# A four-layer decoder stack: query product issued earlier in two attentions, square moved in the last, two DVE waits dropped in the first

### What does this kernel compute?

```python
x = x + _L0_xattn_ref(_layernorm(x), ctx, ctx, ...)   # logits + a position term from a cumulated sigmoid
x = x + _L0_ffn_ref(_layernorm(x), ...)
x = x + _L1_xattn_ref(_layernorm(x), ctx, ctx, mask_Bx1xS2_bf1, ...)             # masked
x = x + _L1_ffn_ref(_layernorm(x), ...)
x = x + _L2_xattn_ref(_layernorm(x), ctx, ctx, mask_SxS2_bk0, mask_BxS2_bk1, ...)  # masked
x = x + _L2_ffn_ref(_layernorm(x), ...)
x = x + _L3_xattn_ref(_layernorm(x), ctx, ...)        # heads of q and k normalised one by one
x = x + _L3_ffn_ref(_layernorm(x), ...)

# a masked attention
q = (Q @ Wq + bq).reshape(B, S, H, dk).transpose(0, 2, 1, 3)
k = (K @ Wk + bk).reshape(B, S, H, dk).transpose(0, 2, 1, 3)
v = (V @ Wv + bv).reshape(B, S, H, dk).transpose(0, 2, 1, 3)
scores = jnp.einsum('bhqd,bhkd->bhqk', q, k) / jnp.sqrt(jnp.float32(dk))
scores = jnp.where(m, scores, jnp.float32(-1000000000.0))
out = jnp.einsum('bhqk,bhkd->bhqd', jax.nn.softmax(scores, axis=-1), v)

# the last attention
q = layernorm(q, ln_g, ln_b)   # over the 8 dimensions of a head
k = layernorm(k, ln_g, ln_b)
```

### Which lines change?

Masked attentions (layers 1 and 2): `project_qv` is split. The query's product gets a semaphore of its own, `q_mm`, and is issued in the pass before, behind the last `turn`, one sample further ahead. The value's product keeps its place behind the scores. VectorE copies the turned tokens (`leave_tokens`) before `leave_keys` and `residual` instead of behind them. ScalarE's `leave_query` waits for `q_mm`. Last attention (layer 3): `square_heads(k + 3)` on ScalarE stands right behind the last exponentials, ahead of two copies. First attention (layer 0): VectorE no longer waits for its own second and third mask ahead of the first two shifts; the waits for the first mask and for the shift before stay. In the masked attentions `copy_turned(k + 1, 2)` on ScalarE moves behind `leave_values(k + 2)`, which now waits for `qv_mm` itself.

```diff
-                def project_qv(k):
+                def project_q(k):
 
                     pe.wait_ge(xT_copied, n0 + k + 1)
-                    pe.wait_ge(ctx_in, 16 * (n0 + k + 1))
                     pe.wait_ge(q_ready, n0 + k)
                     pe.wait_ge(vst_ready, n0 + k)
-                    nc.tensor.matmul(p_q, wq(l, 0), xbT[:], start=True, stop=True)
+                    nc.tensor.matmul(p_q, wq(l, 0), xbT[:], start=True, stop=True).then_inc(q_mm, 1)
+
+                def project_value(k):
+
+                    pe.wait_ge(ctx_in, 16 * (n0 + k + 1))
+                    pe.wait_ge(q_ready, n0 + k + 1)
                     nc.tensor.matmul(p_v, ctxb[:], wq(l, 2), start=True, stop=True).then_inc(qv_mm, 1)
...
                         if left > 2:
-                            project_qv(k + 2)
+                            project_value(k + 2)
...
                         if left > 1:
                             turn(k + 1, 3)
+                        if left > 3:
+                            project_q(k + 3)
...
                 def leave_query(k):
 
-                    act.wait_ge(qv_mm, n0 - B + k + 1)
+                    act.wait_ge(q_mm, n0 - B + k + 1)
...
                             for r in range(QUADS):
                                 exponentiate(k + 1, r)
-                            copy_turned(k + 1, 2)
                         if left > 2:
                             leave_values(k + 2)
                         if left > 1:
+                            copy_turned(k + 1, 2)
                             copy_turned(k + 1, 3)
...
                             exponentiate(k + 1, QUADS - 1)
+                        if left > 3:
+                            square_heads(k + 3)
+                        if left > 1:
                             copy_turned(k + 1, 2)
                         if left > 2:
                             leave_values(k + 2)
-                        if left > 3:
-                            square_heads(k + 3)
...
                         if i == 0:
                             dve.wait_ge(xr_moved, k + 1)
-                            at(k, MASKS[1])
                         elif i == 1:
                             mask(2)
-                            at(k, MASKS[2])
                         at(k, SHIFTS[i - 1] if i else MASKS[0])
...
                             dve.wait_ge(xT_mm, n0 + k + 4)
+                            leave_tokens(k + 3)
                         if left > 2:
                             leave_keys(k + 2)
                         if not first:
                             residual(k)
-                        if left > 3:
-                            leave_tokens(k + 3)
                         if not first:
                             sums(k)
```

More of the change, by code:

```diff
@@ L239, in bass_decoder_stack @@
         qk_used = sem("qk_used")
+        q_mm = sem("q_mm")
         tab_mm = sem("tab_mm")
@@ L722, in attention @@
                     turn_tokens7(0)
-                    project_qv(0)
+                    project_q(0)
+                    project_value(0)
                     project_k7(0)
@@ L727, in attention @@
                     turn_tokens7(1)
+                    project_q(1)
                     for r in range(QUADS - 1):
@@ L1089, in leave_values @@
                         act.wait_ge(v4_ready, n0 + k)
+                        if l in MASKED:
+                            act.wait_ge(qv_mm, n0 - B + k + 1)
                     elif follows(l, k, 2):
@@ L1451, in leave_tokens @@
                     if follows(l - 1, k):
-                        dve.wait_ge(qv_mm, n0 - B + k)
+                        dve.wait_ge(q_mm, n0 - B + k)
                     V.tensor_copy(xbT[:], p_xT7).then_inc(xT_copied, 1)
```

### What did one profiled run look like?

How to read it: one execution, slowest core, us unless ns; L and a number is a source line. 1 busy time by engine, 2 the same in 40 slices (tenths; PEclk the granted TensorE clock), 3 DMA queues, 4 the chain that set the end, 5 groups by cost and what they waited for, 6 DMA issues and landing times. The chain is left out here.

```text
span 2974.0 us, 67779 instructions
## 1 busy us (share of the span) xinstructions
PE 2516.1 (85%) x22988; PEld 1951.1 (66%) x22988; DVE 2095.0 (70%) x3939; ACT 1626.1 (55%) x4127; POOL 351.6 (12%) x812
## 2 busy tenths in 40 slices
PE   4787888878788749997999997998857777799999
PEld 3565655656555536676999995666435556699997
DVE  6999999999999878885111116887878876533333
ACT  3666666666666427774344434776137776344443
POOL 0000000000000001112000000111025554000000
PEclk9898898989889769997999998999879998899999
DMA  2000000000000000000000000000000000000001
GB/s 88 2 3 2 2 3 2 3 2 3 2 2 3 1 2 9 9 9 15 8 14 7 15 0 4 9 10 8 0 7 14 14 14 14 4 11 11 11 11 32
DMA packets 41865, 28.04 MB, mean 9 GB/s; under 512 B 8656, under 2 KB 37840, under 8 KB 41808
## 3 DMA queue, kind: packets, MB, share of 16 engines
q1 hardware_dynamic: 41808, 27.29, 3.1%
HBM read 25.18 MB, written 2.10 MB: 9 GB/s over the span
## 5 line engine op out<-in xcount | busy, mean ns | idle before, releaser
L1815 DVE SCALAR_TENSOR_TENSOR X<-pb,expert_space,X 128x128 f32<-128x128 f32 x768 | 216.3, 344 | 585.7 <-PE pb L964 585.3
L1105 ACT ACTIVATE attention_space<-pb,nmax 128x128 f32<-128x128 f32 x2048 | 559.2, 416 | 69.6 <-DVE nmax L1439 59.7
L1289 ACT ACTIVATE expert_space<-pb,expert_space 128x512 f32<-128x512 f32 x512 | 324.3, 687 | 469.1 <-PE pb L953 446.5
L650 PE MATMUL pb<-cst,attention_space 128*128 128x128 f32 x2048 | 376.1, 313 | 177.0 <-ACT attention_space L1105 176.1
L964 PEld LDWEIGHTS pb<-expert_space 128*128 128x128 f32 x4096 | 484.5, 192 | 33.4 <-DVE X L1815 18.6
L964 PE MATMUL pb<-expert_space 128*128 128x128 f32 x4096 | 485.9, 275 | 19.4 <-ACT expert_space L1289 19.4
L1391 DVE COPY_PREDICATED attention_space<-attention_space 128x1552 f32<-128x1552 uint8 (+2 forms) x192 | 447.7, 2332 | 7.7 <-DVE attention_space L1382 1.8
L650 PEld LDWEIGHTS pb<-cst,attention_space 128*128 128x128 f32 x2048 | 250.6, 156 | 282.5 <-ACT attention_space L1105 266.5
L953 PE MATMUL pb<-XTs,w1s 128*128 128x512 f32 x1536 | 395.8, 402 | 1.0 <-POOL w1s L504 1.0
L953 PEld LDWEIGHTS pb<-XTs,w1s 128*128 128x128 f32 x1536 | 277.4, 189 | 53.0 <-issue 2.1
L1446 DVE TENSOR_REDUCE nmax<-pb 128x4 f32<-128x512 f32 x384 | 238.5, 683 | 45.8 <-PE pb L696 36.1
(11 more groups left out here) (223 smaller groups left out, 3792.6 us busy)
## 6 DMA issues: line engine op xcount, KB each, us to landing
ctxb<-ctx_t SPq DMA_DIRECT2D x128, 64.0 KB, 1.7
expert_space<-f_w SPq DMA_DIRECT2D x16, 256.0 KB, 2.7
expert_space<-f_w SPq DMA_DIRECT2D x32, 128.0 KB, 2.0
ctxv<-ctx_t SPq DMA_DIRECT2D x32, 64.0 KB, 1.7
out<-X SPq DMA_DIRECT2D x8, 256.0 KB, 2.4
wat<-attn_w SPq DMA_DIRECT2D x1, 768.0 KB
attention_space<-iota_in SPq DMA_DIRECT2D x1, 516.0 KB, 6.0
wf<-f_w SPq DMA_DIRECT2D x1, 512.0 KB
```

The lines of the kernel that those rows point to most:

```text
L650: t = nc.tensor.transpose(pbank[4 + r % 2][:, j * S:(j + 1) * S], prob[:, QH * r + j, :], ident)
L1105: e = nc.scalar.activation(prob[:, h, :], src, ACT.Exp, bias=nmax[:, h:h + 1])
L1289: nc.scalar.activation(hT[g % 2][:, c, :], pbank[(g * nch + c) % H_BANKS][:, :], ACT.Gelu, bias=b1b[p][:, c:c + 1]).then_inc(e_gelu, 1)
L1815: a = V.scalar_tensor_tensor(X[:, b, :], pbank[4 + g % Y_BANKS][:, t * D:(t + 1) * D], WGT[:, bass.ds(2 * pair + (b * n + p), 1)], X[:, b, ...
```

### What were the times without the change?

| what | value |
|---|---|
| time, median of 3 runs | 2971.93 us (2971.8 to 2988.66) |
| the profiled execution's own time | 2976.0 us |
| its span in the trace | 2974.0 us |
| busy over the span | PE 85%, DVE 70%, ACT 55%, POOL 12% |
| 500 to 550 us (first attention) | PE 39.44, DVE 48.61, ACT 34.60 us busy of 50 |
| 1900 to 1950 us (second masked attention) | PE 49.70, DVE 44.27, ACT 39.33 us busy of 50 |
| 2300 to 2350 us (last attention) | PE 37.38, DVE 41.05, ACT 36.88, POOL 27.81 us busy of 50 |

### What was expected?

It took VectorE as the first attention's limit, a chain through the query as the masked ones', and VectorE's waits in the last. Savings of 12, 12 and 5 us sum to 29, shaded by 2: 2945 us, range 2934 to 2962 us.

### Did it help?

The kernel now needs 1.2% more time.

The changed kernel takes 3010.73 us (median of 4 runs, 3009.85 to 3011.51) beside 2974.86 us for the kernel before (median of 4, 2971.8 to 2988.66). The ratio is 1.0118, with a 95% interval of 1.0102 to 1.0135: 1.2% slower. The profiled execution took 3009.85 us and its span is 3007.6 us, 33.6 us above the 2974.0 us of before; the medians differ by 35.9 us. The mean granted clock is 0.921 in both profiled executions, so the clock does not explain the difference.

What follows compares the result with a forecast made beforehand.

Steps and rivals of the forecast that it cites:

- The masked attentions: the query leaves the chain and the first exponential comes 0.2 us earlier: Masked attentions: first exponential waits for a maximum instead of the query's end, gaining 0.2 us a pass, 12 us in all.
- The strongest way to a slower time: the token copy delays the keys: Masked attentions: VectorE's earlier token copy delays keys by 0.28 us; at 0.4 us a pass more, the time is 2980 us.
- The first attention: VectorE is the limit, so both dropped waits count in full, 12 us: First attention: two dropped VectorE waits save 0.15 to 0.22 us each, over 32 passes 10 to 14 us, 12 in the sum.
- The last attention: 0.17 us a pass, 5 us: Last attention: VectorE's wait for the square goes, then the rest of its loop takes over; 0.17 us a pass, 5 us.

### Why was the prediction wrong?

It said 2945 us, from 12 us saved in the first attention, 12 us in the masked ones and 5 us in the last, with 2 us taken off. The kernel took 3010.73 us, and 2974.86 us before: slower, and by a way that the prediction did not name.

**The main cause is a new wait in TensorE's stream in the masked attentions.** With the query's product early, the value's product, which stands between the scores and the outputs, was given a wait for ScalarE's move of the query out of PSUM. That move cannot come early: it writes the single slot that the last score product of the sample before still reads, and so it ended 1.65 us behind the scores' start. TensorE's weight loads stood idle 0.60 us a pass in front of the value's product, where before they stood idle 0.0 us. A pass grew from a mean of 7.33 to 7.35 us to one of 7.92 us, some 36 us over 62 passes. Each of the two masked attentions also reached its first scores 2.1 us later: 0.9 us of this is the same wait in its start, and 1.2 us is the query's product of the second sample, which now stands ahead of these scores. With two slots for the moved query, and the order of all work unchanged, the idle time was gone, a pass took 7.24 us, and the kernel took 2963.55 us beside 2981.81 us for the kernel before on that chip (2976.41 us at its fastest). With the value's product behind the denominators, where the wait is over by the time it is reached, it took 2963.3 us beside 2974.36 us. Putting only the wait back there, without the product behind it, brought it to 2984.46 us. So the wait alone is worth some 20 us, and the rest of the loss arises where the value's product stands behind the wait.

Point by point:

- *The masked attentions: the query leaves the chain and the first exponential comes 0.2 us earlier.* The mechanism for ScalarE was right: the first exponential starts 1.95 us behind the scores instead of 2.38 us. The step that failed is that the sum looked at this chain alone and put the value's product, which stayed behind the scores, at no wait. It did not ask what the split had given the value's product to wait for, nor when the moved query's slot comes free. Without the new wait there is a gain, of the forecast 0.2 us a pass or less: passes of 7.17 us (value's product late) and 7.24 us (two slots) against 7.33 to 7.35 us. In the whole kernel the late value's product was worth 7.5 us beside the kernel with the masked attentions put back (2963.3 against 2970.84 us), where 12 us were forecast.
- *The strongest way to a slower time: the token copy delays the keys.* By itself that copy ahead of the keys costs 13.2 us, 2984.03 us against 2970.84 us with the masked attentions otherwise put back; a pass grows by 0.2 us, and the scores wait 0.21 us for the keys. In the changed kernel no wait of the scores for the keys is left, as the query's product fills that time. So this was a real cost of the copy alone, and not the main cause here, since the kernel with the late value's product still has the copy.
- *The first attention: VectorE is the limit, so both dropped waits count in full, 12 us.* The gaps were sized nearly rightly, at 0.15 to 0.22 us: 0.23 us each was saved. The step that failed is the limit. 48.61 us busy of 50 did not make VectorE the limit: its maxima started at 505.02 us, just behind the end of TensorE's base products (501.24 + 3.74 = 504.98 us). After the change they wait 0.58 us for those products, the pass stays at 30.72 us, and the whole stretch came out 0.4 us shorter, less than the 2 to 3 us by which it scatters. The loop runs from the maxima through ScalarE's exponentials and TensorE's stream back to the maxima; that it is closed there is read from the traces and was not tried on its own.
- *The last attention: 0.17 us a pass, 5 us.* It gave 4.3 us, 0.13 us a pass. VectorE's waits for the square (0.40 us) and for the roots (0.16 us) are gone, and its maxima wait 0.70 us for the scores instead of 0.21 us. This term held; everything outside the masked attentions together was worth 3.5 us when the masked attentions alone were put back.

The Trainium skill, page "Perfetto Trace Analysis", section "Optimization Strategy", says that a gap that repeats on the engine that should be saturated can mean that there are too few buffers. The trace agrees: the gap was the 0.60 us of every pass, and the second slot removed it. Why the value's product has to wait at all is that it writes the PSUM bank from which ScalarE reads the query. The Trainium skill, page "PSUM — Partial Sum Buffer", section "PSUM bank collisions raise a hardware error", says that two engines must not access the same bank in the same quarter of its partitions at the same time, even in different columns. No run here shows such a collision, and no run gave the value a bank of its own.

### What carries over to other kernels?

When a producer is moved earlier, follow its result one step further: if the place that its result is copied to is still being read, the copy comes no earlier, and whoever was given a wait for it pays. When one semaphore is split in two, list for each operation behind the split what it waits for now and did not before, and put such a wait where that is long over. A busy share of 97% is no proof that an engine is the limit: look at whether its long operations start just behind another engine's last one, for the gap removed on it may only move there.

### What did the runs show of the hardware?

A predicated copy on VectorE that waited for the semaphore of the mask in front of it started 0.15 us behind the mask's listed end. Without the wait it started 0.08 us ahead of it (507.21 + 0.69 = 507.90 against 507.82 us). The semaphore between these two VectorE operations thus cost 0.23 us each time. The Trainium skill, page "VectorE: DVE Perf Modes", section "The DRAIN you can't avoid", says that the semaphore costs nothing extra there, by a measurement of eight copies. This trace differs for a mask of 2064 16-bit elements in front of a predicated copy, and the measurement decides for this case.

TensorE's load behind the 32-row score products started 0.76 us after the load before it ended, in the masked passes of every kernel; in the kernel before that is at 1904.96 us, about where the last of the score products ends (1903.89 + 1.14 = 1905.03 us). The Trainium skill, page "TensorEngine Tiling (Array Packing)", section "Key Properties", says that a change of tiling mode drains TensorE; the trace agrees with that, though no run took the change of mode away.
